# AdaLN-style FFN with LoRA: the LoRA A products with each hi half loaded once and gate and up's in halves of the array; full-width loads for the last tile of F

**Trace summary.** One profiled execution on the slowest core, in us unless ns is written; L12 is line 12 of the kernel. 1 busy time (PEld: TensorE's weight loads), 2 busy tenths in 40 slices (PEclk: granted clock), 3 DMA queues, 4 the chain that ended last, 5 costly groups with the idle time before them and its releaser, 6 DMA issues.

```text
span 1072.5 us, 26614 instructions
## 1 busy us (share of the span) xinstructions
PE 1040.7 (97%) x10453; PEld 737.0 (69%) x10453; DVE 600.8 (56%) x1308; ACT 368.8 (34%) x487; POOL 133.0 (12%) x103
## 2 busy tenths in 40 slices
PE   6799989999999999999999999999999999999997
PEld 5668666776858667586776858668586776857643
DVE  5854757375473745638275473645628365373556
ACT  4556453151321514224151322504224151332334
POOL 1202020010111102011010111102011010111103
PEclk9899998999999999999999999999999999999999
DMA  9998974453446434454443445434454354443123
GB/s 306 330 370 207 271 196 127 118 157 91 108 125 156 128 84 129 118 152 125 115 152 88 115 125 152 132 84 114 129 157 125 102 151 96 121 125 92 35 54 80
DMA packets 138072, 151.34 MB, mean 141 GB/s; under 512 B 71569, under 2 KB 111122, under 8 KB 136114
## 3 DMA queue, kind: packets, MB, share of 16 engines
q1 hardware_dynamic: 123778, 123.19, 43.2%
q10 hardware_dynamic: 14256, 27.63, 7.7%
HBM read 87.16 MB, written 8.39 MB: 89 GB/s over the span
## 4 chain that ended last, share of the span: by engine, by line
issue 75%; POOL 9%; PE 9%; DMA 3%; DVE 2%; ACT 1%; SPq 1%; ACTq 0%; POOLq 0%; DVEq 0%
POOL act_area L1464 9%; PE ps_o L555 1%; PE ps_o L556 1%; PE ps_o L557 1%; DMA b_gu<-b_lo 1%; PE ps_u L752 1%; DMA w_area<-in_wgT 1%; DMA w_area<-in_wuT 1%; PE ps_g L734 0%; PE ps_g L626 0%; PE ps_u L628 0%; DVE wsum L1392 0%; SPq L416 0%; PE ps_u L556 0%; PE ps_g L556 0%
## 5 line engine op out<-in xcount | busy, mean ns | idle before, releaser
L1464 POOL TENSOR_TENSOR act_area<-gact,act_area 128x512 f16<-128x512 f32 x96 | 118.5, 1234 | 885.7 <-DVE act_area L1208 885.7
L1205 DVE SCALAR_TENSOR_TENSOR gact<-ps_u,gact 128x512 f32<-128x512 f32 x64 | 43.8, 685 | 193.3 <-ACT gact L921 193.3
L555 PE MATMUL ps_g<-x_hi,wg_hi 128*128 128x256 f16 (+1 forms) x508 | 139.5, 275 | 9.1 <-DVE wg_lo L1113 8.6
L556 PE MATMUL ps_g<-x_lo,wg_hi 128*128 128x256 f16 (+1 forms) x508 | 139.5, 275 | 0.0
L557 PE MATMUL ps_g<-x_hi,wg_lo 128*128 128x256 f16 (+1 forms) x508 | 139.4, 274 | 0.0
L555 PE MATMUL ps_u<-x_hi,wu_hi 128*128 128x256 f16 (+1 forms) x508 | 138.9, 274 | 0.0
L556 PE MATMUL ps_u<-x_lo,wu_hi 128*128 128x256 f16 (+1 forms) x508 | 138.8, 273 | 0.0
L557 PE MATMUL ps_u<-x_hi,wu_lo 128*128 128x256 f16 (+1 forms) x508 | 138.8, 273 | 0.0
L555 PE MATMUL ps_o<-wd_both,act_area 128*128 128x512 f16 (+1 forms) x352 | 133.6, 380 | 2.5 <-POOL act_area L1464 1.0
L557 PE MATMUL ps_o<-wd_both,act_area 128*128 128x512 f16 (+1 forms) x352 | 133.4, 379 | 0.0
L556 PE MATMUL ps_o<-wd_both,act_area 128*128 128x512 f16 (+1 forms) x352 | 133.3, 379 | 0.0
(11 more groups left out here) (203 smaller groups left out, 2133.6 us busy)
## 6 DMA issues: line engine op xcount, KB each, us to landing
b_raw<-in_b_all SPq DMA_DIRECT2D x120, 204.0 KB, 3.9
b_gu<-b_hi SPq DMA_DIRECT2D x30, 688.0 KB, 5.5
qhT_area<-in_a_d_all SPq DMA_DIRECT2D x128, 88.0 KB, 2.1
b_gu<-b_lo SPq DMA_DIRECT2D x15, 688.0 KB, 8.3
x_stage<-in_xc SPq DMA_DIRECT2D x16, 512.0 KB, 3.6
xres<-in_x SPq DMA_DIRECT2D x30, 256.0 KB, 2.8
out<-xres SPq DMA_DIRECT2D x30, 256.0 KB, 2.6
x_stage<-in_a_gu_all SPq DMA_DIRECT2D x112, 64.0 KB, 2.6
```

The costliest lines, as they stand in the source:

```text
L555: pe.matmul(psum_out, l_hi, r_hi, start=first, stop=False)
L556: pe.matmul(psum_out, l_hi, r_lo, start=False, stop=False)
L1205: v.scalar_tensor_tensor(out=a, in0=banks[bank][1][0:M, 0:n * CH], scalar=gate_unscale * ACT_SCALE, in1=a, op0=ALU.mult, op1=ALU.mult).the ...
L1464: nc.gpsimd.tensor_tensor(act_lo[0:M, 2 * p:2 * p + n].rearrange("p a n -> p (a n)"), gact[0:M, p % 2, 0:n].rearrange("p a n -> p (a n)"), ...
```

**Starting point.**

| | before |
|---|---|
| time, median of 3 runs | 1075.18 us (1074.82 to 1075.69) |
| profiled execution | 1074.31 us, span 1072.5 us |
| granted TensorE clock, mean | 0.994 |
| PE busy | 1040.7 us (97%), 10453 matmuls |
| PEld busy (weight loads) | 737.0 us (69%) |
| DVE busy | 600.8 us (56%) |
| ACT busy | 368.8 us (34%) |
| POOL busy | 133.0 us (12%) |

**Computes.**

```python
def lora_add(base, inp, A, B):
    Ab = A[layer_idx][lora_indices]
    Bb = B[layer_idx][lora_indices]
    t = jnp.einsum('bri,bni->bnr', Ab, inp)
    return base + jnp.einsum('bor,bnr->bno', Bb, t) * SCALE
gate = lora_add(jnp.einsum('bnh,fh->bnf', x, W_gate), x, A_gate, B_gate)
up = lora_add(jnp.einsum('bnh,fh->bnf', x, W_up), x, A_up, B_up)
act = jax.nn.silu(gate) * up
down = lora_add(jnp.einsum('bnf,hf->bnh', act, W_down), act, A_down, B_down)
...
x = x + ffn(down)    # a second FFN with ternary weights and 8-bit activations, F = 1376 too
```

**Modification.**

`lora_a`: for each 128 rows and each tile of H there were three matmuls of a 128-column stationary operand (x_hi, x_hi again, x_lo) against 128 columns of A. Now there are four, each with the 64 columns of x of one group of two batches, written to one half of the PSUM partitions: x_hi against A hi and A lo side by side (128 columns), and x_lo against A hi (64 columns), for each half. Only a group's own batches are multiplied. `lora_a_down`: for each tile of F there were twelve matmuls of 64 columns; now there are eight, A hi against act_hi and act_lo side by side (128 columns), and A lo against act_hi (64). The hi*lo parts land beside the others in PSUM, and VectorE now copies one part out, adds the other, and then scales and masks: three operations in place of one in `t_d_lanes`, and three over both row tiles in place of four in `t_gu_rows`. The last tile of F of the gate and up weights and of B is stored first of its kind, so that its stationary operand can be read 128 columns wide in place of 96 (the added columns give PSUM rows that nobody reads).

```diff
@@ -68,7 +69,8 @@
     assert CB * R == P and LR == P and GRP == LANES
 
     def b_col(c, m):
-        return c * F0 + m * P if m < B_CUT else G2 * F0 + c * F1 + (m - B_CUT) * P
+        at = 0 if m == KF - 1 else FL + (m - B_CUT) * P
+        return c * F0 + m * P if m < B_CUT else G2 * F0 + c * F1 + at
 
     with ExitStack() as ctx:
         def sb(name, shape, dt):
@@ -107,6 +109,7 @@
         act_b = act_area[:, :].bitcast(F16)
         act_hi = act_b[:, 0:KF * CH].rearrange("p (k n) -> p k n", k=KF)
         act_lo = act_b[:, KF * CH:2 * KF * CH].rearrange("p (k n) -> p k n", k=KF)
+        act_both = act_b[:, 0:2 * KF * CH].rearrange("p (h k n) -> p h k n", h=2, k=KF)
         gact = sb("gact", [P, 2, 2, CH], F32)
 
         t_gu = sb("t_gu", [P, TILES, 2, G2, R], F32)
@@ -251,6 +254,10 @@
         s_h = sem("h_block_made")
         s_hch = sem("h_scale_steps")
         s_qh = sem("qh_made")
+        s_tlo = sem("t_gu_lo_part_copied")
+        s_tsum = sem("t_gu_parts_added")
+        s_tlod = sem("t_d_lo_part_copied")
+        s_tsumd = sem("t_d_parts_added")
         s_tm = sem("t_gu_masked")
         s_thi = sem("t_gu_hi_made")
         s_texp = sem("t_gu_rows_made")
@@ -314,16 +321,22 @@
             src = gT if mat == "g" else uT
             return src[:, t * P * KH:t * P * KH + KH * gu_width(t, cnt)]
 
+        def tile_at(t):
+
+            return 0 if t == KF - 1 else KH * FL + t * P * KH
+
         def split_dest(h, n):
             mat, t, cnt = PIECES[n]
             if mat == "d":
                 return wd[h][0:P if cnt == 2 else FL, t:t + cnt, :].rearrange("p k n -> p (k n)")
             w = wg[h] if mat == "g" else wu[h]
-            return w[:, t * P * KH:t * P * KH + KH * gu_width(t, cnt)]
+            return w[:, tile_at(t):tile_at(t) + KH * gu_width(t, cnt)]
 
         def gu_tile(w, m):
+
+
             M = P if m < KF - 1 else FL
-            return w[:, m * P * KH:m * P * KH + KH * M].rearrange("p (k c) -> p k c", k=KH)
+            return [w[:, tile_at(m) + k * M:tile_at(m) + k * M + P] for k in range(KH)]
 
         def piece_tiles(rnd, n):
 
@@ -557,15 +570,24 @@
                 return pe.matmul(psum_out, l_lo, r_hi, start=False, stop=last)
 
             def lora_a(i):
+
+
                 pe.wait_ge(s_agu_lo, i + 1)
                 pe.wait_ge(s_xhi, i + 1)
                 pe.wait_ge(s_xlo, i + 1)
                 for s in range(TILES):
-                    rows = slice(P * s, P * s + P)
                     for k in range(KH):
-                        a = [a_gu[:, h, TBAT * s:TBAT * s + TBAT, k, :] for h in range(2)]
-                        mm = split_products(ps_x[:, s * P:(s + 1) * P], x_hi[:, k, rows], x_lo[:, k, rows],
-                                            a[0], a[1], k == 0, k == KH - 1)
+                        for h in (0, 1) if k == 0 else (1, 0):
+                            for j in range(2):
+                                g = 2 * s + j
+                                own = slice(g * TG, (g + 1) * TG)
+                                to = ps_x[j * TG:(j + 1) * TG, s * P:(s + 1) * P]
+                                if h == 0:
+                                    mm = pe.matmul(to, x_hi[:, k, own], a_gu[:, :, 2 * g:2 * g + 2, k, :],
+                                                   start=(k == 0), stop=(k == KH - 1))
+                                else:
+                                    pe.matmul(to[:, 0:TG], x_lo[:, k, own], a_gu[:, 0, 2 * g:2 * g + 2, k, :],
+                                              start=False, stop=False)
                     mm.then_inc(s_a, 1)
 
             def turn_t_gu(i):
@@ -578,22 +600,20 @@
 
             def dense_tile(m, c, bank, lora, first=False):
 
-                M = P if m < KF - 1 else FL
                 half = (m % 2) * CH
                 if first:
                     pe.wait_ge(s_free, piece_for("gu"[c], m))
                 w_hi, w_lo = [gu_tile((wg, wu)[c][h], m) for h in range(2)]
                 for k in range(KH):
-                    split_products(banks[bank][c][0:M, half:half + CH], w_hi[:, k, :], w_lo[:, k, :],
+                    split_products(banks[bank][c][:, half:half + CH], w_hi[k], w_lo[k],
                                    x_hi[:, k, :], x_lo[:, k, :], k == 0 and (lora or m % 2 == 0), False)
 
             def lora_tile(m, c, bank, last):
-                M = P if m < KF - 1 else FL
                 half = (m % 2) * CH
                 col = b_col(c, m)
                 for g in range(GRP):
-                    mm = pe.matmul(banks[bank][c][0:M, half + g * TG:half + (g + 1) * TG],
-                                   b_gu[0:LR, g, col:col + M], tst_gu[:, g // 2, c, g % 2, :],
+                    mm = pe.matmul(banks[bank][c][:, half + g * TG:half + (g + 1) * TG],
+                                   b_gu[0:LR, g, col:col + P], tst_gu[:, g // 2, c, g % 2, :],
                                    start=False, stop=(g == GRP - 1 and last))
                 return mm
 
@@ -724,17 +744,21 @@
 
             def lora_a_down(i, beside=True):
 
+
                 pe.wait_ge(s_ad_lo, i + 1)
                 if beside:
                     taken(i, "f", 3)
                 for k in range(KF):
                     K = P if k < KF - 1 else FL
-                    for n, (h, act_half) in enumerate(((0, act_hi), (0, act_lo), (1, act_hi))):
+                    for h in (0, 1) if k == 0 else (1, 0):
                         for g in range(GRP):
-                            mm = pe.matmul(ps_g[0][g * RT:(g + 1) * RT, 0:TG],
-                                           a_d[0:K, h, 2 * g:2 * g + 2, :, k].rearrange("p b r -> p (b r)"),
-                                           act_half[0:K, k, g * TG:(g + 1) * TG],
-                                           start=(k == 0 and n == 0), stop=(k == KF - 1 and n == 2))
+                            own = slice(g * TG, (g + 1) * TG)
+                            to = ps_g[0][g * RT:(g + 1) * RT, 0:2 * TG]
+                            a = a_d[0:K, h, 2 * g:2 * g + 2, :, k].rearrange("p b r -> p (b r)")
+                            if h == 0:
+                                mm = pe.matmul(to, a, act_both[0:K, :, k, own], start=(k == 0), stop=(k == KF - 1))
+                            else:
+                                pe.matmul(to[:, 0:TG], a, act_hi[0:K, k, own], start=False, stop=False)
                 mm.then_inc(s_td, 1)
 
             def down_lora(i):
@@ -1140,15 +1164,18 @@
             def t_gu_rows(i, s):
                 n = TILES * i + s + 1
                 dve.wait_ge(s_a, n if s else TILES * (i + 1))
-                for j in range(2):
-                    p = slice(j * TG, (j + 1) * TG)
-                    v.scalar_tensor_tensor(out=t_gu[p, s].rearrange("p b c r -> p b (c r)"),
-                                           in0=ps_x[p, s * P:(s + 1) * P].rearrange("p (b m) -> p b m", b=TBAT)[
-                                               :, 2 * j:2 * j + 2],
-                                           scalar=T_UNSCALE, in1=mask[p].rearrange("p b c r -> p b (c r)"),
+                if s == 0:
+                    both = t_gu[:, :, :, :, :].rearrange("p s b c r -> p s (b c r)")
+                    parts = ps_x[:, 0:TILES * P].rearrange("p (s h m) -> p s h m", s=TILES, h=2)
+                    own = mask[:, :, :, :].rearrange("p b c r -> p (b c r)").unsqueeze(1).broadcast_to([P, TILES, TG])
+                    v.tensor_copy(both, parts[:, :, 1]).then_inc(s_tlo, 1)
+                    dve.wait_ge(s_tlo, i + 1)
+                    v.tensor_tensor(both, parts[:, :, 0], both, ALU.add).then_inc(s_tsum, 1)
+                    dve.wait_ge(s_tsum, i + 1)
+                    v.scalar_tensor_tensor(out=both, in0=both, scalar=T_UNSCALE, in1=own,
                                            op0=ALU.mult, op1=ALU.mult).then_inc(s_tm, 1)
                 src = t_gu[:, s].rearrange("p b c r -> p c b r")
-                dve.wait_ge(s_tm, 2 * n)
+                dve.wait_ge(s_tm, i + 1)
                 v.tensor_copy(texp_gu[:, s, :, :, :, 0], src).then_inc(s_thi, 1)
                 v.tensor_copy(texp_gu[:, s, :, :, :, 1], src)
                 dve.wait_ge(s_thi, n)
@@ -1158,7 +1185,11 @@
             def t_d_lanes(i):
 
                 dve.wait_ge(s_td, i + 1)
-                v.scalar_tensor_tensor(out=t_d[:, :], in0=ps_g[0][:, 0:TG], scalar=T_UNSCALE, in1=mask_d[:, :],
+                v.tensor_copy(t_d[:, :], ps_g[0][:, TG:2 * TG]).then_inc(s_tlod, 1)
+                dve.wait_ge(s_tlod, i + 1)
+                v.tensor_tensor(t_d[:, :], ps_g[0][:, 0:TG], t_d[:, :], ALU.add).then_inc(s_tsumd, 1)
+                dve.wait_ge(s_tsumd, i + 1)
+                v.scalar_tensor_tensor(out=t_d[:, :], in0=t_d[:, :], scalar=T_UNSCALE, in1=mask_d[:, :],
                                        op0=ALU.mult, op1=ALU.mult).then_inc(s_tmd, 1)
                 dve.wait_ge(s_tmd, i + 1)
                 v.tensor_copy(t_d_hi[:, :], t_d[:, :]).then_inc(s_tdhi, 1)
```

(6 more changed lines are left out.)

**Outcome.** New time over old: 0.9859, so faster.

The changed kernel takes 1059.72 us (median of 4 runs, 1058.02 to 1060.97), the kernel before 1075.0 us in the same comparison: a ratio of 0.9859 with a 95% interval of 0.984 to 0.9877, or 15.3 us less. The profiled execution took 1058.02 us, at a mean granted clock of 0.994, as in the profile before.

The account below looks back on a forecast made before the run. The prediction took TensorE, busy 97% of the span, as the bound. Savings of 0.72, 0.45 and 0.10 us sum to 1.27 us a chunk, over some 14.5 effective chunks 18.4 us, giving 1056.8 us, range 1051 to 1065.

Parts of the forecast that it names:

- 14.5 chunks: Over the whole kernel: the saving of 1.27 us a chunk counts in some 14.5 effective chunks, 18.4 us.
- LoRA A of down: In `lora_a_down`: price is per instruction, 16.3 ns each; 88 matmuls for 132 take 1.43 us, 0.72 us less a chunk.
- LoRA A of gate and up: In `lora_a`: 32 matmuls in array halves side by side, 28 ns each for the 64-column load; 0.45 us less a chunk.
- its rival: In `lora_a`: halves do not overlap, 32 matmuls at about 80 ns, 1.2 us more; about 1082 us; slower had chance 0.03.
- Last tile of F: In LoRA B: the last tile runs 0.05 us longer than a full tile, twice a chunk; 0.10 us less a chunk.
- no idle time around them: In TensorE's queue: changed matmuls have no idle time around them, so savings come off the end in nearly every chunk.
- VectorE: nothing to pay: On VectorE: about 0.6 us more a chunk, but about 1.4 us of slack remain before the transposes; no cost.
- The first chunks: At the kernel's start: the first one or two chunks give no saving, as loads and splits hold PE there.

**Why the prediction was right on the time, and where its steps missed.**

The prediction was 1056.8 us (1051 to 1065), 18.4 us less than before; the kernel took 1059.72 us, 15.3 less. It said that TensorE bounds the kernel and that what LoRA A gives up comes off the end. That held, with one of its terms at nothing. For the two LoRA A stages together it had 0.72 + 0.45 = 1.17 us a chunk, and 0.64 + 0.53 = 1.17 us was measured. That the sum agrees is luck: two errors of 0.08 us cancel, and the second stage was priced by the wrong limit. Of the 3.1 us by which the forecast saving was too large, 1.4 are the last tile's 0.10 us in 14.5 chunks; the other 1.7 belong to the number of chunks that count (below).

**Main cause.** The time fell because two stages of TensorE's queue got shorter, with no wait behind them that took it back: LoRA A of down, with 88 matmuls in place of 132, from about 2.13 to 1.49 us a chunk, and LoRA A of gate and up, worked in two halves of the array side by side, from 1.35 to 0.82 us. With the first undone the kernel took 1066.85 us, and its chunks from the fourth on took 8.26 us more in all than in the changed kernel; with the halves of the array undone in the second it took 1066.62 us, and they took 6.22 us more. Together 14.48 us, of the 14.59 us by which those chunks are shorter than before.

**LoRA A of down: 0.72 us a chunk predicted, 0.64 measured.** The mechanism was right: the price is per instruction, its load counted in, and not per column. With a third more columns in the same 88 matmuls the stage stayed at 1.50 us. The size was off because I divided the whole 2.15 us by 132 matmuls (16.3 ns each). A part does not shrink with their number: eight matmuls follow each other in 0.12 us, so 88 take 1.32 us of the 1.49, and about 0.17 us is for getting in and out of the stage. 44 fewer matmuls gave 0.64 us, 14.5 ns each.

The Trainium skill, in "TensorE: Matmul & The Clock Gate", section "Back-to-back issue gap", gives an issue floor of about 25 ns for a matmul of 1 to 64 columns. By that floor, as an estimate, the 132 matmuls of 64 columns before the change would take 3.3 us; the trace has 2.13 us for them in four column groups. So for matmuls that go side by side the measurement decides against it.

**LoRA A of gate and up: 0.45 us predicted, 0.53 measured.** The prediction took it that the halves run side by side, which held: the 32 matmuls take 0.82 us, 26 ns each, and not the 80 ns each of its rival, in which halves do not overlap; no run here shows such a price. It then put the price on the load of 64 columns, which I estimated at 28 ns by drawing a line between the paces for 32 and for 96 columns. That was the wrong limit. Four matmuls of one tile of H follow in about 0.09 us, 22 ns each; the 192 columns which each half has to take need 0.08 us at 2.4 GHz. With the second matmul of each half widened by 64 columns the stage grew by 0.19 us, where eight times 64 columns ask for 0.21. Loading the hi half once gave only 0.02 us by itself there: with 16 full-width matmuls in place of 24, and the same 3072 columns in a row, the stage took 1.33 us. The gain is that each half multiplies only its own batches: half of the columns' work before was between batches of one half and A of the other, and was masked away.

The Trainium skill, in "TensorEngine Tiling (Array Packing)", section "Theoretical Speedup", gives up to 2 times for a dimension of at most 64. The trace has 1.33 / 0.82 = 1.6 for the stage, its way in and out counted.

**Last tile of F: 0.10 us a chunk predicted, nothing measured in the steady chunks.** This step failed. PE does run the last tile 0.11 us faster, but the down product behind it waits for `act_lo` of that same tile, and that comes at a time which the last tile does not set: on VectorE the act of the last tile stood behind the 1.6 us reduction of `h_scale` and six small operations. So PE's lead turned into a longer wait: gate, up and the ternary blocks took 41.10 us before and 41.10 after. The sign stood in the timeline before: the down product began 0.45 us after the last ternary matmul, where those follow each other in 0.15, and right behind GpSimd's `act_lo`, which ended at 494.16 + 0.67 = 494.83. Timelines of GpSimd and of PE, kernel before:

```profile
494.16 0.67 POOL L1464 TENSOR_TENSOR act_area<-gact,act_area 96x256 f16<-96x256 f32 x1 [3.02 <-DVE act_area L1208]
...
494.28 0.31 PE L626 MATMUL ps_t<-w_area,qT 128*128 128x352 bf16 x1
494.43 0.31 PE L628 MATMUL ps_x<-w_area,qT 128*128 128x352 bf16 x1
494.88 0.39 PE L555 MATMUL ps_o<-wd_both,act_area 128*128 128x512 f16 x1
```

With the act of the last tile put ahead of `h_scale` the kernel took 1052.37 us and this stretch 40.68 us a chunk; with the 96-column loads put back in that kernel it was 40.79. So with the wait away the full loads were worth 0.11 us in every chunk. The prediction said that the changed matmuls stand with no idle time around them; for this one it was 0.3 us of idle time, one stage further on.

**VectorE: nothing to pay, as predicted.** Its longer chain ended 1.73 us ahead of the transposes that need it (1.4 us predicted), with 0.33 us more work a chunk in place of the 0.6 that I had taken. In the third chunk it was 0.65 us ahead, the least of all.

**The first chunks: predicted as one or two lost.** Ahead of the fourth chunk three LoRA A of down and four of gate and up got shorter, some 4 us in all, and in the profiled execution the fourth chunk began only 1.7 us earlier. The two waits of TensorE for the transfers that bring B (`b_gu`) grew there from 5.30 to 6.15 us and from 1.43 to 2.07 us. The prediction's 14.5 chunks were too many: 15.3 us at 1.17 us a chunk are about 13. How much is lost on the average stays open: in four further kernels that have both LoRA A stages shortened the fourth chunk began anywhere between 191.72 and 196.43 us, a spread wider than the saving. That the start also makes most of the noise of the whole time is likely, but not shown, as one execution of each kernel is profiled.

**What to carry to other kernels.**

When matmuls work side by side in column groups, find out first which limit a group is at: the number of instructions or the columns that pass through one group. Fewer matmuls and loads help only at the first (0.64 us here, and a third more columns cost nothing); leaving out columns which a mask throws away helps only at the second (0.51 us, where a third fewer loads gave 0.02). To price a stage from its total, take the part out that does not scale, by the distance from start to start in its middle. And ahead of counting a saving on the bounding engine, look down its queue for the first start that comes later than the pace of its neighbours: a gap of 0.3 us is enough to swallow a saving of 0.1 us, and one change of order on the engine that makes the wait took 5.05 us off here, a third of what the whole change gave.

**What the runs showed of the hardware.**

- Matmuls in four column groups of 32 start 15 ns apart, with 64 or with 128 moving columns alike; in two groups of 64 they start 22 ns apart with 128 and 64 moving columns in turn, and 28 ns apart with 128 in each (0.11 us from 432.76 to 432.87 for four, with the second matmuls widened).
- Four matmuls with a stationary operand of 96 columns and 64 moving ones take 0.16 us in the kernel before (488.28 to the next start at 488.44), with 128 stationary columns 0.11 us (481.38 to 481.49): the narrower load is the slower one. The Trainium skill states for the fast weight load, in "TensorE: Matmul & The Clock Gate", section "Weight-path perf modes — Fast Weight Load (FWL) and DoubleRow", that it needs the full 128 columns; the trace agrees, 40 against 27.5 ns. With 256 moving columns the width of the load made no difference: 0.109 us a matmul at either width.
